# Four instruction streams of a two-layer graph network reordered, three groups of idle TensorE products dropped

## The edit

Only the order of calls in the four lists changes, and eleven idle products are dropped: one `idle_attention(4)` of two, one `idle_between(3)` and one `idle_between(4)` of four groups. No call is added and no buffer, bank or semaphore is changed. On TensorE the groups of idle products at the start are shuffled, the remaining `idle_attention` stands ahead of `weigh(1)`, and the projections of graph 1 stand earlier. On VectorE the last corrections of unit 8 stand ahead of its dot products; on GpSimd the splits of the feed-forward weights (`split_late(4)`, `split_late(5)`) stand about eight calls earlier, and on ScalarE `degrees(1)`, after which those weights are loaded, moves from unit 8 to unit 6. Hunks at lines 684 and 718 are TensorE's, 1008 to 1203 ScalarE's, 1464 to 1671 VectorE's, and from 1793 GpSimd's.

```diff
--- before.py
+++ after.py
@@ -684,30 +684,29 @@
                                   jt == 0 and tt == 0, jt == NT - 1)
                 last.then_inc(sums_psum, 1)
 
+            idle_first(4)
             idle_first(8)
+            idle_first(4)
             idle_first(8)
+            idle_scales(4)
+            idle_nodes(1, 8)
+            spread_first_vectors()
+            idle_scales(4)
+            make_hT(0)
             idle_nodes(0, 6)
-            idle_nodes(1, 8)
-            idle_scales(4)
-            idle_scales(4)
-            spread_first_vectors()
-            idle_first(4)
-            make_hT(0)
-            idle_first(4)
             first_row()
             project_first(0)
             project_first(1)
+            idle_attention(4)
             weigh(1)
+            weigh(2)
             project(0, 1, 0)
-            idle_attention(4)
-            weigh(2)
             weigh(3)
             project(0, 1, 1)
             feature_rows(0)
             transposes(0, 0)
-            idle_attention(4)
+            project(0, 2, 0)
             spread(1)
-            project(0, 2, 0)
             transposes(0, 1)
             project(0, 2, 1)
             feature_columns(0)
@@ -718,53 +717,51 @@
             feature_rows(1)
             project(0, 3, 0)
             feature_columns(1)
-            idle_between(3)
             transposes(1, 0)
             idle_between(3)
             idle_between(4)
             spread(3)
-            idle_between(4)
             transposes(1, 1)
             attention(1, 0)
             attention(1, 1)
             project(0, 3, 1)
             project(1, 0, 0)
             transposes(2, 0)
+            out_project(0, 0)
             spread(4)
-            out_project(0, 0)
             transposes(2, 1)
             attention(2, 0)
             project(1, 0, 1)
             project(1, 1, 0)
...
@@ -1042,99 +1039,99 @@
             feature_rows(1)
             elu_exp(0, 0)
             elu_exp(0, 1)
+            values_hi(0, 3, 0)
             feature_columns(1)
-            values_hi(0, 3, 0)
             prob_hi(1, 0)
             prob_hi(1, 1)
+            elu_hi(0, 0)
+            elu_hi(0, 1)
+            prob_hi(1, 2)
+            prob_hi(1, 3)
             leaky(2, (0, 1))
-            prob_hi(1, 2)
...
             elu_hi(4, 1)
-            leaky(7, (2, 3))
-            prob_hi(6, 0)
             prob_hi(6, 1)
-            adjacency_float(1)
-            values_hi(1, 3, 1)
+            exps(7, (0, 1))
+            exps(7, (2, 3))
             elu_exp(5, 0)
             elu_exp(5, 1)
-            exps(7, (0, 1))
+            prob_hi(6, 2)
+            prob_hi(6, 3)
+            degrees(1)
             elu_hi(5, 0)
-            prob_hi(6, 2)
-            exps(7, (2, 3))
-            prob_hi(6, 3)
             elu_hi(5, 1)
-            leaky(8, (0, 1))
             elu_exp(6, 0)
             prob_hi(7, 0)
+            elu_exp(6, 1)
             prob_hi(7, 1)
-            elu_exp(6, 1)
-            message_weights_hi(0)
-            message_weights_hi(1)
+            leaky(8, (0, 1))
             leaky(8, (2, 3))
             prob_hi(7, 2)
...
@@ -1464,39 +1461,39 @@
             first_node_statistics(0)
             first_node_statistics(1)
             first_node_shifts(0)
+            split_avec()
             first_node_shifts(1)
-            split_avec()
             weigh_first()
             split_first_wa()
             lo_hT(0, 0)
             lo_hT(0, 1)
+            split_own_wa()
             make_mask(0)
+            masked(0, 0)
             make_mask(1)
-            masked(0, 0)
             masked(0, 1)
             rows_with_edges(0)
+            maximum(0, 0)
             rows_with_edges(1)
+            maximum(0, 1)
             values_lo(0, 0, 0)
-            maximum(0, 0)
             values_lo(0, 0, 1)
+            inverse(0, 0)
+            normalise_rows(0, (0, 1))
             node_statistics()
-            maximum(0, 1)
-            inverse(0, 0)
-            split_own_wa()
             split_wa()
-            normalise_rows(0, (0, 1))
             inverse(0, 1)
             normalise_rows(0, (2, 3))
             values_lo(0, 1, 0)
+            values_lo(0, 1, 1)
             feature_lo(0)
             prob_lo(0, 0)
+            prob_lo(0, 1)
             masked(1, 0)
-            prob_lo(0, 1)
+            prob_lo(0, 2)
+            prob_lo(0, 3)
+            values_lo(0, 2, 0)
             masked(1, 1)
-            prob_lo(0, 2)
-            values_lo(0, 1, 1)
-            values_lo(0, 2, 0)
-            prob_lo(0, 3)
...
@@ -1506,85 +1503,85 @@
             inverse(1)
             normalise_rows(1, (0, 1, 2, 3))
             feature_lo(1)
-            maximum(2)
             elu(0, 0)
+            elu(0, 1)
             prob_lo(1, 0)
             prob_lo(1, 1)
-            elu(0, 1)
+            maximum(2)
+            values_lo(0, 3, 0)
+            prob_lo(1, 2)
+            prob_lo(1, 3)
             masked(3, 0)
-            prob_lo(1, 2)
             masked(3, 1)
-            prob_lo(1, 3)
             maximum(3)
-            values_lo(0, 3, 0)
             inverse(2)
...
@@ -1596,10 +1593,10 @@
             elu_lo(7, 1)
             prob_lo(8, 0)
             prob_lo(8, 1)
+            prob_lo(8, 2)
+            prob_lo(8, 3)
             out_scalars(1, 0)
-            prob_lo(8, 2)
             out_scalars(1, 1)
-            prob_lo(8, 3)
             masked(9, 0)
             masked(9, 1)
             elu(8, 0)
...
@@ -1793,81 +1790,81 @@
             weights_lo(0)
             weights_lo(1)
             weights_lo(2)
+            split_late(0)
             node_scales()
-            split_late(0)
-            split_late(1)
             normalise_nodes()
-            split_late(2)
             weights_lo(3)
             zero_featrow()
+            split_late(1)
             elu_less(0, 0)
+            elu_less(0, 1)
...
             elu_less(4, 0)
             elu_less(4, 1)
-            elu_lo(4, 0)
+            split_adjacency(3)
             normalise_rows(6, (0, 1))
             normalise_rows(6, (2, 3))
+            elu_lo(4, 0)
             elu_lo(4, 1)
+            message_weights_lo(0)
             elu_less(5, 0)
             elu_less(5, 1)
-            split_adjacency(2)
+            normalise_rows(7, (0, 1))
+            normalise_rows(7, (2, 3))
             elu_lo(5, 0)
-            normalise_rows(7, (0, 1))
             elu_lo(5, 1)
-            normalise_rows(7, (2, 3))
             elu_less(6, 0)
-            split_adjacency(3)
             elu_less(6, 1)
+            split_late(4)
+            split_late(5)
             elu_lo(6, 0)
             elu_lo(6, 1)
             elu_less(7, 0)
             elu_less(7, 1)
-            message_weights_lo(0)
+            message_weights_lo(1)
+            add_beta(1)
             scale_message_bias()
-            message_weights_lo(1)
-            split_late(4)
             elu_less(8, 0)
-            split_late(5)
             elu_less(8, 1)
             elu_lo(8, 0)
+            add_output_bias(0, 0)
             elu_lo(8, 1)
-            add_output_bias(0, 0)
...
```

More of the change, by code:

```diff
@@ L738, in _ @@
             project(1, 1, 0)
+            transposes(3, 0)
+            spread(5)
             attention(2, 1)
-            spread(5)
-            transposes(3, 0)
             out_project(0, 1)
+            project(1, 1, 1)
+            project(1, 2, 0)
             transposes(3, 1)
             attention(3, 0)
+            transposes(4, 0)
+            spread(6)
             attention(3, 1)
-            project(1, 1, 1)
-            transposes(4, 0)
             out_project(0, 2)
-            spread(6)
+            project(1, 2, 1)
             transposes(4, 1)
             attention(4, 0)
+            transposes(5, 0)
+            spread(7)
+            attention(4, 1)
             out_project(0, 3)
[L753 to L756, removed]
+            transposes(5, 1)
             project(1, 3, 0)
-            spread(7)
-            transposes(5, 1)
+            project(1, 3, 1)
             attention(5, 0)
+            transposes(6, 0)
             attention(5, 1)
-            transposes(6, 0)
-            project(1, 3, 1)
+            spread(8)
+            transposes(6, 1)
             out_project(1, 0)
-            transposes(6, 1)
             attention(6, 0)
-            spread(8)
             attention(6, 1)
@@ L1010, in _ @@
             normalise_nodes(0)
+            weights_hi(0)
             normalise_nodes(1)
-            weights_hi(0)
             split_hT(0, 0)
@@ L1025, in _ @@
             weights_hi(2)
+            values_hi(0, 1, 1)
             feature_rows(0)
@@ L1029, in _ @@
             prob_hi(0, 2)
-            values_hi(0, 1, 1)
+            prob_hi(0, 3)
             values_hi(0, 2, 0)
-            weights_hi(3)
-            prob_hi(0, 3)
             values_hi(0, 2, 1)
             feature_columns(0)
+            weights_hi(3)
             leaky(1, (0, 1))
```

(231 more changed lines are left out.)

## What the kernel has to compute

```python
def _gat_heads(x, adj, W, a):
    Wh = jnp.einsum('bnf,hfo->bhno', x, W)
    f1 = jnp.einsum('bhno,ho->bhn', Wh, a[:, :O])
    f2 = jnp.einsum('bhno,ho->bhn', Wh, a[:, O:])
    e = f1[:, :, :, None] + f2[:, :, None, :]
    e = jnp.where(e > 0, e, LEAKY_ALPHA * e)
    e = jnp.where(adj[None, None] > 0, e, NEG_INF)
    attn = jax.nn.softmax(e, axis=-1)
    return jnp.einsum('bhnm,bhmo->bhno', attn, Wh)
...
    h = jax.nn.elu(_gat_heads(enc_inputs, adj, W_heads, a_heads))
    h = jnp.transpose(h, (0, 2, 1, 3)).reshape(B, N, -1)
    out = jax.nn.elu(_gat_heads(h, adj, W_out[None], a_out[None])[:, 0])
    ffn = jnp.maximum(out @ w1 + b1, 0.0) @ w2 + b2
    y = ffn + out                                   # then LayerNorm
...
    # message layer; a is adj, deg its row sums
    out = deg[None, :, None] * (mi + b) + jnp.einsum('ij,bjo->bio', a, mj)
...
h = jnp.maximum(_layernorm(x, axis=-1), 0.0)
x = x + _L0_gnn_ref(h, ...)
h = jnp.maximum(_layernorm(x, axis=-1), 0.0)
x = x + _L1_gnn_ref(h, ...)
```

## Where the time went without the edit

| | us |
|---|---|
| timed executions, median of 3 | 198.4 |
| lowest, highest | 198.31, 198.77 |
| span of the profiled execution, slowest core | 196.4 |
| spans of the eight cores in it | 195.5 to 196.4 |
| TensorE busy (share of the span) | 186.0 (95%) |
| VectorE busy | 141.8 (72%) |
| ScalarE busy | 135.4 (69%) |
| GpSimd busy | 107.8 (55%) |

### Its profile

How to read it: one execution, slowest core, us unless ns; L and a number is a source line. 1 busy time by engine, 2 the same in 40 slices (tenths; PEclk the granted TensorE clock), 3 DMA queues, 4 the chain that set the end, 5 groups by cost and what they waited for, 6 DMA issues and landing times. The chain is left out here.

```text
span 196.4 us, 3772 instructions; the slowest of 8 cores (195.5 to 196.4 us)
## 1 busy us (share of the span) xinstructions
PE 186.0 (95%) x1279; PEld 168.3 (86%) x1279; DVE 141.8 (72%) x379; ACT 135.4 (69%) x284; POOL 107.8 (55%) x152
## 2 busy tenths in 40 slices
PE   4999989999999999999999999998978999999994
PEld 4988778798998898989989989898968998899794
DVE  0697898989687293596698576379565997798752
ACT  3529759869998994689999959863598446723410
POOL 4322089664255657683445976556866447945600
PEclk9999999999999999999999999999999999999999
DMA  4999000099200000003003002104200000000033
GB/s 130 249 255 355 33 0 0 5 252 133 73 2 0 0 5 0 0 2 110 0 0 110 1 0 60 52 0 123 92 0 3 0 0 3 0 0 3 4 105 107
DMA packets 8802, 11.13 MB, mean 57 GB/s; under 512 B 968, under 2 KB 6736, under 8 KB 8656
## 3 DMA queue, kind: packets, MB, share of 16 engines
q1 hardware_dynamic: 8784, 10.90, 19.7%
HBM read 9.85 MB, written 1.05 MB: 55 GB/s over the span
## 5 line engine op out<-in xcount | busy, mean ns | idle before, releaser
L1296 DVE TENSOR_TENSOR pT_lo<-banks,pT_hi 128x512 fp32r<-128x512 f32 x40 | 26.5, 684 | 10.0 <-ACT pT_hi L820 10.0
L892 ACT ACTIVATE p<-p,nm 128x512 f32<-128x512 f32 x40 | 28.5, 722 | 1.3 <-DVE nm L1279 1.3
L1254 DVE CUSTOM_DVE_ANT_0 q<-mask,banks,some 128x512 f32<-128x512 bf16 x36 | 25.1, 744 | 4.7 <-issue 2.1
L1689 POOL TENSOR_TENSOR h_lo<-yb,h_hi 128x512 fp32r<-128x512 f32 x14 | 18.0, 1295 | 14.4 <-ACT h_hi L820 14.4
L820 ACT ACTIVATE pT_hi<-banks 128x512 fp32r<-128x512 f32 x40 | 22.6, 599 | 4.1 <-PE banks L554 3.5
L1684 POOL TENSOR_SCALAR yb<-yb 128x512 f32<-128x512 f32 x20 | 12.5, 630 | 22.7 <-ACT yb L917 22.7
L554 PE MATMUL banks<-ident,p 128*128 128x128 f32 x144 | 19.5, 276 | 0.4 <-DVE pT_lo L1296 0.4
L917 ACT ACTIVATE yb<-banks 128x512 f32<-128x512 f32 x20 | 11.4, 593 | 11.4 <-PE banks L415 11.4
L871 ACT ACTIVATE p<-q,f1col 128x512 f32<-128x512 f32 x28 | 18.6, 722 | 0.1
L413 PE MATMUL banks<-Wo_hi,h_hi 128*128 128x256 f32 x64 | 18.4, 287 | 0.0
L554 PEld LDWEIGHTS banks<-ident,p 128*128 128x128 f32 x144 | 16.1, 140 | 2.5 <-DVE pT_lo L1296 1.3
(11 more groups left out here) (218 smaller groups left out, 607.1 us busy)
## 6 DMA issues: line engine op xcount, KB each, us to landing
p<-adj SPq DMA_DIRECT2D x2, 512.0 KB, 7.5
xb<-x SPq DMA_DIRECT2D x2, 512.0 KB, 10.3
p<-L_gnn_W_out SPq DMA_DIRECT2D x1, 1024.0 KB, 12.9
turned_heads<-W_heads_turned SPq DMA_DIRECT2D x1, 768.0 KB, 11.2
xa<-x SPq DMA_DIRECT2D x2, 256.0 KB, 3.9
y<-L_gnn_W_heads SPq DMA_DIRECT2D x2, 256.0 KB, 6.9
yb<-L_gnn_W_heads SPq DMA_DIRECT2D x2, 256.0 KB, 10.7
xa<-adj_turned SPq DMA_DIRECT2D x1, 512.0 KB, 5.0
```

What stands on the lines that cost most here:

```text
L892: nc.scalar.activation(p[:, t, :], p[:, t, :], ACT.Exp, bias=nm[:, n % 2, t:t + 1], accum_out=rsum[:, t:t + 1]).then_inc(unit_exp, 1)
L1254: nc.vector.tensor_tensor_reduce(out=q[:, t, :], in0=mask[:, t, :], in1=psum("row", n)[:, :], scale=some[:, t:t + 1] if n else 1.0, scalar ...
L1296: tt(pT[1][:, jt, :], psum(tr_step(n), jt)[:, :], f32(pT[0][:, jt, :]), ALU.subtract).then_inc(probs_lo, 1)
L1689: tt(lo, part, f32(hi), ALU.subtract).then_inc(elu_lo_made, 1)
```

## A guess before measuring

TensorE's own stream was taken to bound about 26 to 130 us, with a second gain late, at the first output attention. 198.4 - 0.9 - 0.9 = 196.6 us, 8 times in 10 between 195.3 and 198.5.

## Measured

New time over old: 0.996, so close to no change.

| | executions | time, us | ratio to before (95% interval) |
|---|---|---|---|
| before | 16 | 198.62 (198.21 to 199.38) | |
| changed | 16 | 198.17 (195.98 to 199.96) | 0.996 (0.9941 to 0.998) |

The change makes the kernel 0.4% faster (the two medians lie 0.45 us apart), where 196.6 us were forecast, 0.9% under the first median. The spread is the first thing to read. Three executions took 195.98, 196.33 and 196.44 us; in them every core has a mean granted clock of 1.000. The other thirteen took 197.95 to 199.96 us, and in each at least one core has a mean clock of 0.983; over all sixteen that is 30 of 128 cores. Nothing lies between the two groups. (Executions in which a whole die is slowed are left out of all ratios; three of the thirteen are counted so.)

What follows compares the result with a forecast made beforehand.

Steps and rivals of the forecast that it cites:

- 0.9 us for dropped idle products: TensorE, about 26 to 130 us: three groups of idle products cost 1.7 us together, of which 0.9 us comes back.
- 0.9 us for corrections moved ahead of dot products: First output attention, VectorE's `pT_lo` at 137.01: made before the dot products, some 1.4 us should go, 0.9 counted.
- The strongest counter-case: `idle_attention` before `weigh(1)` waits for four masks, early orders stall transposes, dropped products give nothing: 199.3 us; slower 0.14.
- Only work taken out of TensorE's queue shortens the stretch to 130 us: From about 26 us TensorE's own stream bounds the kernel; a call moved on another engine shortens nothing there.
- the first gap: Place of the first dropped idle group on TensorE, 25.54 to 26.38 us, said to cost 0.84 us.
- the gap ahead of the last masks: 2.06 us before the last unit's masks start at 139.67; some 1.4 us should go, 0.9 counted.

## Looking back

### Why the forecast was right in direction and more than twice too large

**The main cause of the measured outcome is TensorE's clock.** The new lists are worth 2.3 us at full clock (196.33 us in the median of the executions without a fall, for 198.62). In 13 of 16 executions at least one of eight cores pays 2 us of that back. The order of TensorE's calls at about 17 us brings this on: a second group of eight two-column products, `weigh(2)`, now runs right behind the first, `weigh(1)`, in front of a projection and not behind it, and the granted clock then falls from 2.4 to 1.2 GHz for nearly 7 us. With `weigh(2)` alone moved back behind the projection the kernel took 196.32 us, 0.990 of before (0.9867 to 0.9933), and none of 32 cores fell; nor did any of 64 (eight executions) with the same move and the dropped idle products put back. As changed the kernel took 198.17 us, 0.996 of before, and 30 of 128 cores fell. A core that falls spans 196.2 us and one that doesn't 194.0 (medians over all executions), and since the slowest of eight cores is timed, these 30 falls are enough to set the median. Sixteen such products in a row are not the cause by themselves: `weigh(2)` and `weigh(3)` run so in the kernel before and in the one with `weigh(2)` moved back, 2.3 to 2.9 us behind the start of `weigh(1)`, at full clock.

**The step that failed: the sum was worked out at full clock.** The forecast added two gains, 0.9 us for dropped idle products and 0.9 us for corrections moved ahead of dot products, and gave 196.6 us. The executions in which no core falls took 195.98 to 196.44 us, so at full clock the sum was only 0.3 us off, and that in part by luck: the reordering itself took 1.6 us out of the stretch from unit 0 to unit 8, which the forecast had at nothing, and 1.1 us ahead of unit 0 and 0.5 us behind `spread(9)` were lost, which it had at nothing too. It had no term for what the front of TensorE's list does to the clock, though the diff moves idle products and small products there. The strongest counter-case did name the front, but for a wait of TensorE, not for the clock.

**The wait that the counter-case named is there, and isn't the cause.** TensorE waits 0.79 us for the masks on every core. With six more idle products to fill it, 8 of 10 executions still had a fallen core and the kernel took 198.32 us (the trace that shows the wait filled is of one of the other two); with the wait kept and `weigh(2)` moved, none had. Nor is the wait what the front costs at full clock: from the first spread to the transposes of unit 0 cores need 15.5 us with the idle products in front and 15.5 us with them back behind the projection, for 14.2 to 15.4 us before. So some 1 us is lost there in the new orders, behind other waits.

**"Only work taken out of TensorE's queue shortens the stretch to 130 us": wrong.** The forecast read TensorE's 20.00 busy of 20 us as a bound. Dropping the eleven products in the old order moved nothing (0.9996 of before, 0.9982 to 1.001): TensorE waited 0.6 us for `featrow` in the first gap, which the forecast had priced at 0.84 us, and came to the next call 1.73 to 1.98 us behind the start of the transposes, with these products and without. The new orders without the drop gave 0.9973 of before (0.9956 to 0.9991), and together they gave 0.990 (both with `weigh(2)` back, at full clock). The filler had hidden that TensorE was waiting for VectorE; idle products count as busy. On the stretch from unit 0 to unit 8 the orders took 1.6 us (105.4 to 103.8) and the drop then another 0.8 us (to 103.0). The forecast's 0.9 us was the right size for the drop in the new orders; in the old order it took only 0.3 us off this stretch (105.4 to 105.1), and the larger part of the gain was the orders' own.

**The late correction: the wait is gone, but alone it brings no time.** TensorE waited 0.70 us in the first output attention for VectorE's correction; with the correction ahead of the dot products it waits for nothing there on any core, and that attention is 0.96 us shorter (2.87 for 3.83). The stage from the transposes of unit 8 to `spread(9)` shrank from 8.65 to 7.67 us, 1.0 us for the 0.9 forecast; the gap ahead of the last masks went from 2.06 to 1.54 us, where 1.4 us of it were to go. But the correction moved alone gave 1.0028 of before (0.9999 to 1.0058): its median core was 0.5 us shorter (195.5 for 196.0) and its slowest cores were not. Where the rest of the gain stays then isn't shown. The stages behind give 0.5 us back in the changed kernel, which wasn't forecast.

**What decides which core falls is open.** In the changed kernel's trace the cores whose small products started at 16.96 to 17.14 us fell and those at 17.99 us and later didn't, and these starts follow the arrival of the first loads. The start alone doesn't sort them: with the wait filled, cores started at 17.25 to 18.41 us and kept the clock in the one execution that was traced. With the sixteen products started at 15.82 to 16.97 us and no wait for masks ahead of them, none fell; one that started them at 17.73 us, after waiting 0.91 us for late weights, did. Whether it is the small products in a row, the idle time ahead of them or the moment that counts, these runs don't separate. The Trainium skill, page "TensorE: Matmul & The Clock Gate", Part 1, says that the window in which the hardware watches TensorE's activity is free-running and doesn't start anew with the kernel, so that the moment of a change of clock varies from run to run. That agrees with one list falling on 30 of 128 cores, though no run here shows such a window. The same page, section "Why this matters for your kernels", names long idle gaps between bursts as what to avoid; in the falls that were traced the wait shortly ahead of the small products is 0.79 us, and 0.91 us in the one with late weights.

### What to carry to other kernels

Idle products make TensorE's busy share say nothing about its bound: subtract them before calling a stretch bound by TensorE, and look for what each group stood in for. When a diff moves small products or idle groups in the first 30 us, look at what the small products then stand behind and in front of, and give a fall of the clock a price and a chance: here 2.9 us of stage, 2 us of span, on one core in four, which on eight cores timed by the slowest is most executions. A spread that splits into two groups, 196.3 and 198.3 us, is read from the cores' clocks before anything else.

### What the runs showed of the hardware that was not expected

- A fall to half clock came at 19.9 us, 0.9 us after sixteen two-column products had ended and while full 256-column products were running 0.12 us apart; they then ran 0.21 us apart. In the view of cores all that shows of it is a mean clock of 0.983.
- Cores on one die fall one by one: in the profiled execution two cores of each die fell and two did not.
- TensorE reads as 2.00 busy of 2.00 us at half clock too. Only the count of products (12 for 20) and the clock column tell.
- In the run with only the late corrections moved, whose start is that of the kernel before, one execution also had a single core at 0.983, and another all four cores of one die at 0.975 to 0.986. One of the executions of the kernel before that were timed beside the experiments had a core at 0.975. So the fall isn't quite tied to the new front. Such single falls are rare there (1 of 152 cores in that group, 30 of 128 with the change).
